# Second attention of an audio tower: two heads' exponentials from PSUM, an earlier reciprocal, and projection pieces behind the turns

### What does this kernel compute?

```python
# L1_attn, v = layernorm(h)
q = (v @ WQ).reshape(B, S, H, C)
k = (v @ WK).reshape(B, S, H, C)
val = (v @ WV).reshape(B, S, H, C)
scores = jnp.einsum('bshc,bthc->bsth', q, k) * SCALE
A = jax.nn.softmax(scores, axis=2)
u = jnp.einsum('bsth,bthc->bshc', A, val).reshape(B, S, H * C)
return u @ Wout + bout
...
h = h + _L1_attn_ref(_layernorm(h, axis=-1), ...)
```

### What was edited?

In each sample DVE subtracts the maximum of six heads only; its maxima are now negated, kept in two buffers, and added. ACT, once the subtraction is done, takes the exponentials of heads 6 and 7 from the score banks, one activation of 128x128 for each with the negated maximum as bias, and then those of the six others from diff. The banks are released by a new semaphore, direct_sb, after the two short activations. DVE's reciprocal of sample s-2 stands ahead of the statistics of s-3, and the product behind them. On PE a piece comes after the turns instead of before them, and ACT copies the probabilities before the piece instead of after it.

```diff
--- before.py
+++ after.py
@@ -2113,21 +2113,22 @@
     m.rounds = TG
     H, V, W = HEADS, C + 1, C + 2
     START, HOME = (4, 2, 0, 6), (2, 0, 2, 0)
+    HD = 6
     T = Doubled(nc, ctx, m, "a1", m.h, 0, 4)
     w_a, w_m = m.a1_weights
     u = [sb(f"u{b}", [P, TS, H // 2, P]) for b in range(2)]
     v = [sb(f"v{b}", [P, TS, H * V + W - V]) for b in range(2)]
-    diff = sb("diff", [P, H, P])
+    diff = sb("diff", [P, HD, P])
     ex = [sb(f"ex{b}", [P, H, P]) for b in range(2)]
     prob = [sb(f"prob{b}", [P, 2, H, C]) for b in range(2)]
-    rmax, rec = sb("rmax", [P, H]), sb("rec", [P, H])
+    rmax, rec = [sb(f"rmax{b}", [P, H]) for b in range(2)], sb("rec", [P, H])
     part, sum4, sum2, sum1 = (sb(n, [P, k, C]) for n, k in (("part", H), ("sum4", 4), ("sum2", 2), ("sum1", 1)))
 
     ones_set = ctx.enter_context(nc.semaphore("a1_ones_set"))
     base_sb = step("base_sb")
     uv_ps, uv_sb = step("uv_ps", 4), step("uv_sb", 4)
     score_ps, max_sb, diff_sb, exp_sb = step("score_ps", TS), step("max_sb", TS), step("diff_sb", TS), step("exp_sb", TS)
-    turn_ps, prob_sb = step("turn_ps", TS), step("prob_sb", TS)
+    turn_ps, prob_sb, direct_sb = step("turn_ps", TS), step("prob_sb", TS), step("direct_sb", TS)
     sum_ps, rec_sb, part_sb = step("sum_ps", TS), step("rec_sb", TS), step("part_sb", TS)
     add_sb, h_sb, h_stat = step("add_sb", 3 * TS), step("h_sb", TS), step("h_stat", TS)
     m.h_last, m.h_rounds = h_sb, TG - 1
@@ -2142,7 +2143,7 @@
 
 
 
-        lags = dict(now=0, lag1=1, lag2=2, lag3=3)
+        lags = dict(now=0, lag1=1, sums=2, lag2=2, lag3=3)
         slots = {(0, "x1"): lambda g, b: turned(g + early, (b + early) % 2)}
         for n in range(3):
             slots[n + 1, "x0"] = (lambda g, b, n=n: piece(g, b, n)) if piece else None
@@ -2245,7 +2246,7 @@
         if k == 0 or first:
             eng.wait_ge(T.xs_sb.sem, T.xs_sb.at(g))
         if not first:
-            eng.wait_ge(diff_sb.sem, diff_sb.at(g - 1, k + 1))
+            eng.wait_ge(direct_sb.sem, direct_sb.at(g - 1, k + 1))
         if first and k == 0:
             eng.wait_ge(m.a1_weights_sb, 2)
         if first and k == 2:
@@ -2277,9 +2278,9 @@
             last = isinstance(g, int) and g == TG - 1
             if s < 2:
                 eng.wait_ge(uv_sb.sem, uv_sb.at(g, s + 3))
-                eng.wait_ge(diff_sb.sem, diff_sb.at(g - 1, s + 3))
+                eng.wait_ge(direct_sb.sem, direct_sb.at(g - 1, s + 3))
             else:
-                eng.wait_ge(diff_sb.sem, diff_sb.at(g, s - 1))
+                eng.wait_ge(direct_sb.sem, direct_sb.at(g, s - 1))
                 if not last:
                     eng.wait_ge(uv_sb.sem, uv_sb.at(g + 1, s - 1))
             for h, rows in enumerate(HALVES):
@@ -2321,29 +2322,32 @@
             m.early["e1_turn"](eng)
 
         def e1_logits():
-            eng.wait_ge(diff_sb.sem, diff_sb.at(TG - 1, 3))
+            eng.wait_ge(direct_sb.sem, direct_sb.at(TG - 1, 3))
             m.early["e1_logits"](eng)
 
         after = {("last", 2): e1_turn, ("last", 3): e1_logits, TS: lambda: m.early["e1_turn_hot"](eng)}
-        rounds(eng, ("now", "x0", "lag1", "lag2", "x1"), turned, piece, done=1, after=after,
+        rounds(eng, ("now", "lag1", "x0", "lag2", "x1"), turned, piece, done=1, after=after,
                now=now, lag1=lag1, lag2=lag2)
 
     def dve(eng):
         def now(g, b, s):
             eng.wait_ge(score_ps.sem, score_ps.at(g, s + 1))
             src = m.ps[:, score_bank(s):score_bank(s) + 2, :].rearrange("p a (j t) -> p (a j) t", t=P)
-            eng.tensor_reduce(rmax[:, :], src, AX, ALU.max).then_inc(max_sb.sem, 1)
+            eng.tensor_reduce(rmax[s % 2][:, :], src, AX, ALU.max, negate=True).then_inc(max_sb.sem, 1)
             eng.wait_ge(max_sb.sem, max_sb.at(g, s + 1))
             eng.wait_ge(exp_sb.sem, exp_sb.at(g, s) if s else exp_sb.at(g - 1))
-            eng.tensor_tensor(diff[:, :, :], src, bc(rmax[:, :], [P, H, P]), ALU.subtract).then_inc(diff_sb.sem, 1)
+            eng.tensor_tensor(diff[:, :, :], src[:, 0:HD, :], bc(rmax[s % 2][:, 0:HD], [P, HD, P]), ALU.add).then_inc(diff_sb.sem, 1)
+
+        src2 = m.ps[:, 6:8, :].rearrange("p a (j t) -> p (a j) t", t=P)
+
+        def sums(g, b, s):
+            eng.wait_ge(sum_ps.sem, sum_ps.at(g, s + 1))
+            eng.reciprocal(rec[:, :], src2[:, :, C]).then_inc(rec_sb.sem, 1)
 
         def lag2(g, b, s):
-            eng.wait_ge(sum_ps.sem, sum_ps.at(g, s + 1))
-            src = m.ps[:, 6:8, :].rearrange("p a (j t) -> p (a j) t", t=P)
-            eng.reciprocal(rec[:, :], src[:, :, C]).then_inc(rec_sb.sem, 1)
             eng.wait_ge(rec_sb.sem, rec_sb.at(g, s + 1))
             eng.wait_ge(add_sb.sem, add_sb.at(g, 3 * s - 2) if s else add_sb.at(g - 1, 3 * TS - 2))
-            eng.tensor_tensor(part[:, :, :], src[:, :, 0:C], bc(rec[:, :], [P, H, C]), ALU.mult).then_inc(part_sb.sem, 1)
+            eng.tensor_tensor(part[:, :, :], src2[:, :, 0:C], bc(rec[:, :], [P, H, C]), ALU.mult).then_inc(part_sb.sem, 1)
 
         def lag3(g, b, s):
             eng.wait_ge(h_sb.sem, h_sb.at(g, s + 1))
@@ -2363,8 +2367,8 @@
         after["tail"] = lambda: m.early["e1_choose"](eng)
         after[TS] = lambda: m.early["e1_turned_hot"](eng)
         m.left["a1"] = last
-        rounds(eng, ("now", "lag3", "lag2"), lambda g, b: None, after=after, until=TS + 2,
-               now=now, lag2=lag2, lag3=lag3)
+        rounds(eng, ("now", "sums", "lag3", "lag2"), lambda g, b: None, after=after, until=TS + 2,
+               now=now, sums=sums, lag2=lag2, lag3=lag3)
 
     def act(eng):
         def turned(g, b):
@@ -2388,7 +2392,11 @@
         def now(g, b, s):
             eng.wait_ge(diff_sb.sem, diff_sb.at(g, s + 1))
             eng.wait_ge(turn_ps.sem, turn_ps.at(g, s - 1) if s >= 2 else turn_ps.at(g - 1, s + 3))
-            nc.scalar.activation(ex[s % 2][:, :, :], diff[:, :, :], ACT.Exp).then_inc(exp_sb.sem, 1)
+            for j in range(HD, H):
+                act = nc.scalar.activation(ex[s % 2][:, j, :], m.ps[:, score_bank(s) + 1, (j - 4) * P:(j - 3) * P], ACT.Exp,
+                                           bias=rmax[s % 2][:, j:j + 1])
+            act.then_inc(direct_sb.sem, 1)
+            nc.scalar.activation(ex[s % 2][:, 0:HD, :], diff[:, :, :], ACT.Exp).then_inc(exp_sb.sem, 1)
 
         def lag1(g, b, s):
             eng.wait_ge(turn_ps.sem, turn_ps.at(g, s + 1))
@@ -2398,7 +2406,7 @@
 
         after = {"prologue": lambda: eng.preload_act_table_set(LOGS), 1: m.left["act"], ("second", 0): lambda: m.parts["n5"][1](eng, 1),
                  ("late", 2): lambda: m.parts["n6"][1](eng, 0), ("last", 2): lambda: m.early["e1_act"](eng)}
-        rounds(eng, ("x0", "lag1", "now", "x1"), turned, piece, after=after, now=now, lag1=lag1)
+        rounds(eng, ("lag1", "x0", "now", "x1"), turned, piece, after=after, now=now, lag1=lag1)
 
     return dict(pool=pool, pe=pe, dve=dve, act=act)
```

### Where does the old version spend its time?

The page is one execution under the profiler, slowest core; times in us unless marked ns, Lnnn a source line. Parts: engine busy times, 40 slices in busy tenths (PEclk is TensorE's granted clock), DMA queues, the critical chain, the costliest instruction groups (busy, mean ns, idle before and its releaser), DMA issues. The chain is left out here.

```text
span 920.7 us, 37183 instructions
## 1 busy us (share of the span) xinstructions
PE 857.1 (93%) x13496; PEld 639.3 (69%) x13496; DVE 707.4 (77%) x1984; ACT 633.8 (69%) x1216; POOL 516.8 (56%) x817
## 2 busy tenths in 40 slices
PE   8899987999899999999999988889999999978998
PEld 3355655777687888888888875556555565657887
DVE  6678656888675778878888877988888888996654
ACT  2455575888667777787777866777777777764544
POOL 0001116988684778788788777556565565564210
PEclk9999998999999999999999999999999999999999
DMA  7634000000000000000000000000000000000101
GB/s 158 188 70 103 1 1 1 2 0 0 2 1 2 3 4 2 0 0 0 0 0 0 0 3 2 1 3 1 0 0 0 0 0 0 1 2 15 27 23 31
DMA packets 10660, 14.90 MB, mean 16 GB/s; under 512 B 8864, under 2 KB 9120, under 8 KB 9760
## 3 DMA queue, kind: packets, MB, share of 16 engines
q1 hardware_dynamic: 10400, 13.39, 6.1%
q10 hardware_dynamic: 192, 0.59, 0.3%
HBM read 11.89 MB, written 2.10 MB: 15 GB/s over the span
## 5 line engine op out<-in xcount | busy, mean ns | idle before, releaser
L1994 ACT ACTIVATE e_hid<-ps,cst 128x512 f32<-128x512 f32 x256 | 152.8, 694 | 11.9 <-PE ps L1757 11.1
L1683 POOL TENSOR_TENSOR e_acc<-e_acc,e_part 128x512 f32<-128x512 f32 x96 | 124.3, 1295 | 33.6 <-DVE e_part L1923 30.8
L1769 PEld LDWEIGHTS ps<-ew,e_hid 128*64 128x64 f32 x4096 | 126.1, 138 | 20.3 <-issue 9.8
L1769 PE MATMUL ps<-ew,e_hid 128*64 128x64 f32 x4096 | 136.4, 224 | 1.2 <-DVE e_part L1923 0.7
L1757 PE MATMUL ps<-e_xs,ew 64*128 64x256 f32 x1024 | 124.3, 387 | 0.0
L1923 DVE TENSOR_TENSOR e_part<-ps,e_wt 128x512 f32<-128x512 f32 x128 | 85.3, 684 | 34.3 <-PE ps L1769 30.9
L1757 PEld LDWEIGHTS ps<-e_xs,ew 64*128 64x128 f32 x1024 | 95.6, 189 | 12.9 <-ACT e_hid L1994 1.1
L2221 POOL TENSOR_TENSOR a_sum<-a_part 128x256 f32<-128x256 f32 x64 | 46.9, 733 | 79.1 <-DVE a_part L2346 79.1
L2391 ACT ACTIVATE a_ex<-a_diff 128x1024 f32<-128x1024 f32 x64 | 67.7, 1057 | 23.5 <-DVE a_diff L2338 23.5
L2335 DVE TENSOR_REDUCE a_rmax<-ps 128x8 f32<-128x1024 f32 x64 | 77.8, 1216 | 4.6 <-PE ps L2286 4.2
L2338 DVE TENSOR_TENSOR a_diff<-ps,a_rmax 128x1024 f32<-128x1024 f32 x64 | 78.4, 1224 | 2.9 <-DVE a_rmax L2335 0.2
(11 more groups left out here) (288 smaller groups left out, 1960.2 us busy)
## 6 DMA issues: line engine op xcount, KB each, us to landing
x_in<-x_dram SPq DMA_DIRECT2D x12, 384.0 KB, 6.4
cst<-cst_dram SPq DMA_DIRECT2D x1, 3133.0 KB, 14.6
out_dram<-e_res SPq DMA_DIRECT2D x16, 128.0 KB, 2.0
ew<-ew_dram SPq DMA_DIRECT2D x1, 1024.0 KB, 8.6
x_in<-x_dram SPq DMA_DIRECT2D x5, 192.0 KB, 5.5
x_in<-x_dram ACTq DMA_DIRECT2D x3, 192.0 KB, 4.4
ew<-ew_dram SPq DMA_DIRECT2D x1, 512.0 KB, 9.4
cst<-cst_dram SPq DMA_DIRECT2D x1, 448.0 KB, 9.0
```

The lines of the kernel that those rows point to most:

```text
L1683: eng.tensor_tensor(acc[:, :, :, :], acc[:, :, :, :], part[n % RING][:, :, :, :], ALU.add).then_inc(sum_sb.sem, 1)
L1769: mm = eng.matmul(m.ps[rows, 6 + n % 2, to:to + C], hid[e][:, a:a + C], w2[:, e * C:e * C + C], start=True, stop=True)
L1994: nc.scalar.activation(hid[e][:, :].rearrange("p (r t) -> p r t", r=2), m.ps[:, home(n):home(n) + 2, j * 256:(j + 1) * 256], ACT.Relu, bia ...
```

### What were the times without the change?

| | |
|---|---|
| measured, median of 3 (lowest, highest) | 926.76 us (924.28, 928.18) |
| profiled execution: its own time, span | 922.54 us, 920.7 us |
| busy over the span: PE, DVE, ACT, POOL | 857.1, 707.4, 633.8, 516.8 us |
| second attention's scores, first and last start | 564.2 to 820.4 us |
| stretch 640 to 680 us, busy: PE, DVE, ACT, POOL | 37.78, 34.01, 30.44, 24.09 us |
| granted PE clock there | 1.00 |
| ACT's copy to xs (128x512), mean of one, 600 to 800 us | 578 ns |

### Did it help?

Change in run time: +0.98%.

The changed kernel took 935.75 us (median; 934.81 to 936.62), beside 925.56 us for the kernel before on the same chip: a ratio of 1.0098, 95% interval 1.0069 to 1.0128. It is slower by about 1%, and outside the predicted range of 913 to 931 us.

A forecast was written before the change was run, and what follows sets the result against it. It took the second attention's loop through PE and the piece's copy on ACT as the bound: 3.84 to 3.99 us a sample against 4.0. A gain of 0.07 us times 64 samples, 4.5 us, gave 922.3 us, between 913 and 931.

The forecast's parts named there:

- the exit of a piece through ACT: Second attention: next scores need the piece's banks; 1.17 us to its copy's start, 1.02 copying, about 0.1 to the scores.
- the allowance for the exponentials behind the piece copy: Second attention, ACT: exponentials running behind that copy hold the turns back by 0 to 0.15 us a sample.
- the forecast's sum: Second attention, per sample: scores 0.96, turns 0.59, then 1.17, 1.02 and about 0.1 us for the piece, 3.84 us.
- the waits for xs and for the copy of the probabilities: Second attention, PE: these waits, now lying earlier, vanish inside the 3.84 to 3.99 us a sample.
- DVE's relief: Second attention: a quarter less subtraction and the reciprocal out of the loop save DVE about 0.3 us a sample, beside PE.
- The case on the other side: Second attention: short activations and the copy ahead delay turns by 0.3 us; 4.14 us a sample, about 935 us; slower: 0.20.
- the forecast's own 0.44 and 0.82 us for the exponentials: Second attention, ACT: 128 elements estimated at 0.22 us per activation, 768 at 0.82; exponentials grow by 0.2 us a sample.
- the case of 3.6 us a sample: Second attention: the loop closes sooner with PE the limit, near 903 us; called unlikely, chance of faster overall 0.46.

### Why was the prediction wrong?

**The main cause.** The change is slower because its two halves, the new orders of PE and ACT and the short activations, meet in one chain on ACT. The words: PE makes the scores of a sample, ACT their exponentials, PE turns these (the turns), ACT copies the turned tile out (the probabilities); a piece is a projection for a later round, which PE puts into the score banks and ACT copies out. With pieces behind the turns, ACT must copy the probabilities and then the piece before it comes to the next sample's exponentials, for which the next turns wait; and the exponentials, now two short activations and one of 768 columns, take 1.35 us from their first start where the single one took 1.06. The chain from turns to turns, 0.75 + 0.92 + 0.91 + 0.50 + 0.85 + 0.10 us, is 4.03 us; an unhindered sample of the kernel before took 3.50. Once a round of four samples the copy to xs (the turned input of the next round) stands in the chain too, which then takes 4.56 to 4.76 us. The new order also takes a wait away, so that the mean sample grew less than the plain one, from 4.03 to 4.21 us. Neither half costs time without the other: with the old orders of PE and ACT and the short activations kept, the kernel took 922.61 us (ratio 0.9942, 0.9920 to 0.9964), with the new orders and no short activations 923.45 us (0.9967, 0.9951 to 0.9983), and with both 935.75 us (1.0098, 1.0069 to 1.0128). The first two ratios are to 927.63 us for the kernel before, the third to 925.56. Both of the first two have DVE's new order. With four heads taken from the score banks in place of two the loop was 4.34 us and the kernel took 954.51 us, so the length of this chain sets the time.

**What bounds the stage.** The prediction said that order counts more than busy time, and named the exit of a piece through ACT as what the next scores wait for: scores, turns, piece, piece copy, scores. The trace bears that out as one of two closed paths; scores do start 0.05 us after the piece copy has ended (715.17 and 715.22). But it is the shorter one. With turns 0.96 us behind the scores, as in the forecast, its terms measured in the changed kernel make 0.96 + 0.52 + 1.15 + 1.07 = 3.70 us, and the chain through ACT takes 4.03.

**The steps that failed.** Two steps failed, and they weigh about the same. The first is the allowance for the exponentials behind the piece copy: it held the turns back by 0 to 0.15 us, which made 3.84 to 3.99 us a sample. Measured, the turns started 1.34 us after the scores (711.14 to 712.48) instead of 0.96, a delay of 0.38 us (0.33 in the next sample). The other terms came out 0.14 us shorter than in the forecast's sum, so this sample took 4.08 us, and plain samples 4.07 in the mean. The allowance was never summed as a path of its own. Followed from turns to turns, two full copies of 0.92 and 0.91 us stand between the turns and the exponentials, and 1.35 us of exponentials stand between the copies and the next turns. The forecast went round the loop through PE and took the one through ACT as a correction to it.

The second is that the waits for xs and for the copy of the probabilities were to vanish inside the plain sample's time, and that the next norm's turns got no term there. The two samples that hold them took 4.50 and 4.22 us, which raises the mean from 4.07 to 4.21, by 0.14 us. Had these two been plain samples, 4.07 beside 4.03 us would have made some 3 us more and a time near 928 us by this estimate, inside the range.

**The short activations.** They were estimated at 0.22 us each, by a line through the durations of 512 and 1024 columns. They take 0.37 us each (mean of 96 between 600 and 800 us), but overlap, and two of them hold ACT for 0.50 us (715.06 to 715.56). The six-head one took 0.85 us, not 0.82. So 0.50 for 0.44 and 0.85 for 0.82, together 0.09 us of the 0.38, not the main part. The Trainium skill, page "ScalarE: Activation LUTs", section "What ACT_TABLE_LOAD costs", gives an activation with a per-partition bias pointer a cost of 280 ns plus 0.833 ns a column, and 186 ns in place of the 280 where scale and bias are immediate. For 128 columns that is 387 ns, and the trace agrees with 367 ns. The same section has activations in a row overlap by about 93 ns, which would make 294 ns a step; the trace shows 250 (0.99 us for four), and the measurement decides.

**The waits that should have vanished.** The forecast let the wait for xs disappear inside the new order. It went from 0.61 us ahead of the piece to 0.73 us ahead of the turns, and in total from 7.4 us in 13 waits to 7.7 us in 12, since PE already waited for xs before the turns of a round's first sample: they write the bank that xs is copied from. The sample with that wait takes 4.50 us in the mean, against 4.32 before. The other wait, of the next norm's turns for the probabilities, did vanish: in the changed kernel they start at 706.20 with no idle time, and the sample that holds them takes 4.22 us in the mean instead of 4.80. They still hold PE, so it stays longer than a plain one.

**DVE's share.** The prediction put DVE's relief beside PE, worth nothing by itself. In the changed kernel that holds: DVE was busy for 692.4 us instead of 707.4, and the span grew; with four heads taken away from the subtraction it had still less to do, at 954.51 us. In the kernel before it does not hold in every sample. There ACT waited 15.8 us between 600 and 800 us for the subtraction before its exponentials, once for 0.67 us just ahead of the copy to xs, for which the piece waited in turn. With the old orders of PE and ACT and DVE's lighter work, the sample with that copy took 3.89 us in the mean instead of 4.32, which outweighs the 0.18 us that each of the two plain samples lost.

**The case on the other side.** The prediction priced a delay of 0.3 us, from the short activations and the copy ahead of them, at 4.14 us a sample and about 935 us. The mechanism is the one that was found, and the measured 935.75 us is close to its price, but in part by luck: the delay of 0.38 us made plain samples of 4.07 us, not 4.14, and the rest came from the two samples of each round whose waits or turns did not vanish. It had a chance of 0.20. The chain would have told more: with the forecast's own 0.44 and 0.82 us for the exponentials, and the other terms as measured in the changed kernel, it sums to 0.75 + 0.92 + 0.91 + 0.44 + 0.82 + 0.10 = 3.94 us, and with some 0.6 us for the copy to xs once in four samples it comes to about 4.1 us on average, which is slower than the 4.0 us it was compared with. (For the case of 3.6 us a sample the same sum gives about 901 us, not 903.)

**What stays open.** How the gain of the version with the old orders of PE and ACT splits between the shorter subtraction and DVE's earlier reciprocal was not tried, nor the new orders of PE and ACT without DVE's.

### What carries over to other kernels?

In a software pipeline over several engines, write down every closed path from one block to the same block of the next sample, the one that passes through each engine's own queue too, and sum each by differences of starts; the longest is the period, however idle the engines are. A reordering that puts one more operation into such a path, and a change that makes an operation in it longer, have to be priced together: here the kernel was 0.3 to 0.6% quicker with either alone, and 1% slower with both. Before a wait is said to vanish, look at which other instruction already waits for the same semaphore, and at which engine's queue the awaited operation stands in: here the copy to xs was one more link of the chain.

### What did the runs show of the hardware?

The cost of short activations lies in their number more than in their columns: four of 128 columns with a bias per partition held ACT for 0.99 us, longer than one copy of 1024 columns, which held it for 0.92. The same 256 columns that two of them cover in 0.50 us add only 0.19 us to one exponential (0.85 us for 768 columns, 0.66 us for 512).
